# Attention scores of a two-branch layer as f32r products of 24 rows a head instead of f32 products over masked rows

## The edit

Each head gets 32 rows of its own in `terms`: three sets of 8 rows hold q and k in f32r high and low parts (q high with k high, q low with k high, q high with k low, in one order or another), and spare rows hold ones on k's side and the negated maximum's high and low parts on q's side. ScalarE writes the high parts, VectorE the low parts (`low_of`), and DMA puts both on their rows. The same tile serves maxima and exponentials; a half of either is now eight f32r products of 128 columns with a weight load each, and the product with `negrow`, the masked copies `km` and `qm`, and the f32 `q_sb` and `k_sb` are gone. For the maxima the spare rows are still zero on q's side or, in a tile that is used again, are zeroed first by a DMA. The columns of ones in V lie so that the sums of both halves fit one tile of 128 columns; the reciprocal is taken of 128 columns instead of 256, and the sums come by two DMAs instead of one. Several stages stand one slot or half a slot earlier, the first rounds have another order, and ScalarE issues the three large weight loads.

```diff
-        q_sb = sb("q_sb", [P, NP, 2 * P])
-        k_sb = sb("k_sb", [P, NP, 2 * P])
-        qm = sb("qm", [P, 2, R, 2 * P])
-        km = sb("km", [P, NP, R, 2 * P])
-
-
-        v_aug = sb("v_aug", [P, B, H, 32])
+        parts = sb("parts", [P, 2, 4, 2 * P], F32R)
...
+        terms = sb("terms", [P, NT, R, 2, 2 * P], F32R)
...
-        maxrow = sb("maxrow", [2 * H, 2, P], BF16)
-        negrow = sb("negrow", [P, 2, R, P], BF16)
+        maxrow = sb("maxrow", [2 * H, 2, P], F32R)
...
-        l_sb = sb("l_sb", [P, 2, 2 * P])
-        rl = sb("rl", [P, 2, 2 * P])
+        l_sb = sb("l_sb", [P, 2, P])
+        rl = sb("rl", [P, 2, P])
...
-        X_OF = {(2, 0): 2, (3, 0): 3} | {(2 * p + 7, 1): NP + p for p in range(NP)}
-        KQ_OF = {(2, 1): 2, (3, 1): 3} | {(2 * p + 8, 0): NP + p for p in range(NP)}
-        V_OF = {(1, 0): 0, (1, 1): 1, (4, 0): 2, (5, 0): 3} | {(2 * p + 8, 1): NP + p for p in range(NP)}
+        X_OF = {(2, 0): 2, (3, 0): 3} | {(2 * p + 7, 0): NP + p for p in range(NP)}
+        KQ_OF = {(2, 1): 2, (3, 1): 3} | {(2 * p + 7, 1): NP + p for p in range(NP)}
+        V_OF = {(1, 0): 0, (1, 1): 1, (4, 0): 2, (5, 0): 3} | {(2 * p + 8, 0): NP + p for p in range(NP)}
...
+            def take_terms(f, t, which, *parts_of):
+
+                into = terms[t:t + 125:4, f % NT]
+                into = into if which == (0, 1) else into[:, :, which[0], :]
+                lo, hi = parts_of
+                sp.dma_start(into.bitcast(F32), parts[:, f % 2, lo:hi, :].bitcast(F32)).then_inc(terms_in[f % 2], 16)
+
+            def terms_high(f):
+
+                if f < NT:
+                    sp.wait_ge(terms_set, 2 * (f + 1))
                 else:
-                    sp.wait_ge(qm_zero, 1)
-                for r in range(R):
-                    sp.dma_start(qm[r:r + 125:4, f % 2, r, :], q_sb[r:r + 125:4, p, :]).then_inc(qm_in[f % 2], 16)
+                    sp.wait_ge(sk_ready, 4 * (f - NT + 1))
+                    sp.dma_start(terms[3:116:16, f % NT, :, 0, :].bitcast(F32),
+                                 terms[7:120:16, f % NT, :, 0, :].bitcast(F32))\
+                        .then_inc(terms_in[f % 2], 16)
+                sp.wait_ge(k_hi, f + 1)
+                take_terms(f, 0, (1,), 1, 2)
+                sp.wait_ge(q_hi, f + 1)
+                take_terms(f, 0, (0,), 2, 3)
+
+            def terms_low(f):
+                sp.wait_ge(k_lo, f + 1)
+                if f:
+                    take_terms(f, 2, (0, 1), 2, 4)
+                sp.wait_ge(q_lo, f + 1)
+                take_terms(f, 1, (0, 1), 0, 2)
 
             def max_rows(i):
 
                 sp.wait_ge(maxrow_ready, i + 1)
-                if i >= 2:
-                    sp.wait_ge(sk_ready, 2 * (i - 1))
-                else:
-                    sp.wait_ge(row_set, 1)
-                sp.dma_start(negrow[0:113:16, i % 2], maxrow[:, i % 2, :]).then_inc(neg_in[i % 2], 16)
+                _, c = pair_of(i)
+                sp.dma_start(terms[3:116:16, i // 2 % NT, :, 0, c].bitcast(F32), maxrow[:, i % 2, :].bitcast(F32))                    .then_inc(neg_in[i % 2], 16)
 
             def sum_rows(i):
 
                 sp.wait_ge(o_out, i + 1)
                 if i >= 2:
                     sp.wait_ge(rec_done, i - 1)
-                else:
-                    sp.wait_ge(l_set, 1)
-                sp.dma_start(l_sb[0:127:2, i % 2, :], o_sb[1:128:2, i % 2, :]).then_inc(l_in[i % 2], 16)
+                sp.dma_start(l_sb[0:127:2, i % 2, :], o_sb[1:128:2, i % 2, 0:P]).then_inc(l_in[i % 2], 16)
+                sp.dma_start(l_sb[1:128:2, i % 2, :], o_sb[0:127:2, i % 2, P:2 * P]).then_inc(l_in[i % 2], 16)
 
             def gates_out(c):
                 sp.wait_ge(gT_sb, c + 1)
...
-                at(load_weights, {0: 0, 1: 1, 2: 2}.get(n))
+                at(terms_high, SPLIT_AT.get(n))
                 at(max_rows, item_at(n - 1))
-                at(mask_q, QM_OF.get(n))
+                at(terms_low, SPLIT_AT.get(n))
+                at(sum_rows, item_at(n - 3))
...
+            def high_of(src, part, bias, f, done):
+                if f >= 2:
+                    act.wait_ge(*terms_full(f - 2))
                 if f < NP:
-                    act.activation(q_sb[:, p, :], q_bank(f), ACT.Identity, bias=bq_sb).then_inc(q_ready, 1)
-                    act.activation(k_sb[:, p, :], k_bank(f), ACT.Identity, bias=bk_sb).then_inc(k_ready, 1)
+                    act.activation(parts[:, f % 2, part, :], src, ACT.Identity, bias=bias).then_inc(done, 1)
                 else:
-                    act.copy(q_sb[:, p, :], q_bank(f)).then_inc(q_ready, 1)
-                    act.copy(k_sb[:, p, :], k_bank(f)).then_inc(k_ready, 1)
+                    act.copy(parts[:, f % 2, part, :], src).then_inc(done, 1)
+
+            def evac_k(f):
+                high_of(k_bank(f), 1, bk_sb, f, k_hi)
+
...
+                if f == 0:
+
+                    act.wait_ge(terms_set, 2)
+                    act.wait_ge(q_hi, 1)
+                    act.wait_ge(k_lo, 1)
+                    act.dma_start(terms[2:127:4, 0].bitcast(F32), parts[:, 0, 2:4, :].bitcast(F32)).then_inc(terms_in[0], 16)
             for n in range(SLOTS):
-                at(evac_o, item_at(n - 4))
                 evac_round(n - 1, 1)
                 at(exps, item_at(n - 2), 0)
+                at(load_weights, {0: 0, 1: 1, 2: 2}.get(n))
                 at(take_maxrow, item_at(n - 1))
...
-                for n in range(2):
-                    g = 2 * half + n
-                    mm = pe.matmul(s_out[:, 4 * P * n:4 * P * (n + 1)].rearrange("p (r k) -> p r k", r=R),
-                                   q_sb[rows32(g), p, c], km[rows32(g), p, :, c],
-                                   start=not causal, stop=True, skip_group_check=causal)
+                for r in range(R):
+                    for n in range(2):
+                        of = terms[rows32(2 * half + n), i // 2 % NT, r]
...
-                    pe.wait_ge(qm_in[(i // 2) % 2], 64 * (i // 4 + 1))
                 if u:
                     pe.wait_ge(exp_done, u)
                 else:
                     pe.wait_ge(max_done, 4)
-                for n in range(2):
-                    g = 2 * (1 - half) + n
-                    pe.matmul(t_ps[:, 4 * P * n:4 * P * (n + 1)].rearrange("p (r q) -> p r q", r=R),
-                              k_sb[rows32(g), p, c], qm[rows32(g), (i // 2) % 2, :, c], start=True, stop=False)
                 if half == 0:
                     pe.wait_ge(neg_in[i % 2], 16 * (i // 2 + 1))
-                for n in range(2):
-                    g = 2 * (1 - half) + n
-                    mm = pe.matmul(t_ps[:, 4 * P * n:4 * P * (n + 1)], ones_bf[32 * g:32 * g + 17, :],
-                                   negrow[32 * g:32 * g + 17, i % 2].rearrange("p r q -> p (r q)"),
-                                   start=False, stop=True)
+                for r in range(R):
+                    for n in range(2):
+                        of = terms[rows32(2 * (1 - half) + n), i // 2 % NT, r]
+                        at_c = P * (R * n + r)
+                        mm = pe.matmul(t_ps[:, at_c:at_c + P], of[:, 1, c], of[:, 0, c], start=True, stop=True)
                 mm.then_inc(sk_ready, 1)
...
             pe.wait_ge(consts, 1)
-            keep_busy(14)
+            keep_busy(8)
+            round_k(0)
+            keep_busy(2)
+            round_k(1)
+            keep_busy(2)
             pe.wait_ge(consts, 2)
             round_x(0)
-            round_k(0)
             round_q(0)
-            keep_busy(4)
-            scores_for_max(0, 0)
-            round_k(1)
-            scores_for_max(0, 1)
-            keep_busy(5)
+            keep_busy(2)
             round_x(1)
             round_q(1)
-            keep_busy(2)
+            keep_busy(6)
+            scores_for_max(0, 0)
+            scores_for_max(0, 1)
+            keep_busy(3)
...
                 at(probs_v, item_at(n - 3), 0)
+                at(project_o, item_at(n - 5))
+                at(probs_v, item_at(n - 3), 1)
                 front_round(n, 0)
                 at(scores_for_max, item_at(n), 1)
                 at(scores_for_exp, item_at(n - 2), 1)
-                at(probs_v, item_at(n - 3), 1)
                 at(gates_transpose, GATE_T.get(n))
                 for J in EARLY.get(n, ()):
                     ff_block(J)
-                at(project_o, item_at(n - 5))
                 front_round(n, 1)
             for J in range(N_EARLY, NC * NJ):
                 ff_block(J)
...
+            def low_of(src, low, high, bias, f, hi_done, done):
+                dve.wait_ge(hi_done, f + 1)
+                part = parts[:, f % 2, high, :].bitcast(F32)
+                if f < NP:
+                    dve.scalar_tensor_tensor(out=parts[:, f % 2, low, :], in0=src, scalar=bias, in1=part,
+                                             op0=ALU.add, op1=ALU.subtract).then_inc(done, 1)
+                else:
```

(110 more changed lines are left out.)

76 lines of the change are left out of this document (33 added, 43 removed).

## The program it belongs to

```python
# x: (8, 128, 128), ctx: (8, 128, 128), 16 heads of 8, all f32
x = x + cross_attention(layernorm(x), ctx)     # no mask; Wq, bq, Wk, bk, Wv, bv, Wo, bo
xn = layernorm(x)
# dense branch: causal self-attention with 16 heads, then a gated MLP
scores = einsum('bhqd,bhkd->bhqk', q, k) / sqrt(8)
attn = softmax(where(causal, scores, min))
h = xn + rmsnorm((attn @ v) @ wo, attn_norm_w)
dense = h + rmsnorm(silu(h @ w1) * (h @ w3) @ w2, ff_norm_w)
# sparse branch: 8 experts on xn, all computed, the best two weighted
sparse = rmsnorm(sum of topw * (silu(xn @ ew1) * (xn @ ew3)) @ ew2, moe_norm_w)
return x + dense + sparse
```

## Baseline

| | before |
|---|---|
| time, median of 3 runs (lowest to highest) | 195.96 us (195.91 to 196.13) |
| the profiled execution's own time, and its span | 195.85 us, 194.1 us |
| busy of the span: PE, PEld, DVE, ACT, POOL | 168.9, 103.2, 137.3, 97.7, 102.9 us |
| PE and DVE busy, 46 to 64 us (cross, then self items) | 15.50 and 13.08 of 18 us |
| PE and DVE busy, 82 to 100 us (self items) | 16.91 and 15.18 of 18 us |
| PE and DVE busy, 118 to 145 us (last items and MLP blocks) | 25.27 and 23.11 of 27 us |
| PE and DVE busy, 145 to 194 us (MLP blocks alone, then the end) | 40.14 and 25.75 of 49 us |
| chain that ended last, by engine | PE 54%, DVE 19%, POOL 8%, ACT 8%, issue 7%, DMA 2% |

### Profiler output for the unedited kernel

The page is one execution under the profiler, slowest core; times in us unless marked ns, Lnnn a source line. Parts: engine busy times, 40 slices in busy tenths (PEclk is TensorE's granted clock), DMA queues, the critical chain, the costliest instruction groups (busy, mean ns, idle before and its releaser), DMA issues.

```text
span 194.1 us, 3964 instructions
## 1 busy us (share of the span) xinstructions
PE 168.9 (87%) x1399; PEld 103.2 (53%) x1399; DVE 137.3 (71%) x236; ACT 97.7 (50%) x250; POOL 102.9 (53%) x193
## 2 busy tenths in 40 slices
PE   7889989797889897898997698789996999999950
PEld 2334444452354443353442245369985888888840
DVE  6465845399892988886997897779893348874262
ACT  2454497764367544383672655564343364422650
POOL 6800699339988449886463388544578043200122
PEclk9999999999999999999999999999999999999996
DMA  5943410000100001001000056000820000010001
GB/s 174 289 151 145 162 32 17 20 29 25 36 15 22 24 15 44 3 8 39 14 25 24 17 208 246 14 17 3 326 122 0 3 0 2 12 42 3 2 0 54
DMA packets 7748, 11.57 MB, mean 60 GB/s; under 512 B 1776, under 2 KB 6448, under 8 KB 7216
## 3 DMA queue, kind: packets, MB, share of 16 engines
q1 hardware_dynamic: 7440, 10.99, 16.6%
q10 hardware_dynamic: 288, 0.33, 0.6%
HBM read 8.53 MB, written 0.56 MB: 47 GB/s over the span
## 4 chain that ended last, share of the span: by engine, by line
PE 54%; DVE 19%; POOL 8%; ACT 8%; issue 7%; DMA 2%; POOLq 1%; DVEq 0%; ACTq 0%
PE s_ps L816 9%; DVE negmax L1017 8%; DVE rl L1035 4%; PE t_ps L842 4%; PE f_ps L913 4%; PE m_ps L878 3%; PE s_ps L896 3%; PE o_ps L866 3%; PE s_ps L810 3%; PE s_ps L897 3%; PE s_ps L898 3%; PE t_ps L896 3%; PE m_ps L913 2%; PE t_ps L897 2%; PE t_ps L898 2%
## 5 line engine op out<-in xcount | busy, mean ns | idle before, releaser
L1017 DVE TENSOR_REDUCE negmax<-s_ps 128x8 f32<-128x1024 f32 x30 | 36.6, 1220 | 19.6 <-PE s_ps L816 19.2
L623 ACT ACTIVATE probs<-t_ps 128x1024 f32<-128x1024 f32 x32 | 32.9, 1029 | 34.0 <-PE t_ps L848 32.2
L842 PE MATMUL t_ps<-qm,k_sb 32*128 32x512 f32 x128 | 36.1, 639 | 1.1 <-ACT probs L623 1.1
L816 PE MATMUL s_ps<-km,q_sb 32*128 32x512 f32 x120 | 33.8, 640 | 2.1 <-DVE negmax L1017 1.3
L1035 DVE RECIPROCAL rl<-l_sb 128x256 f32<-128x256 f32 x16 | 27.9, 1744 | 0.3 <-DMA l_sb<-o_sb 0.3
L470 POOL TENSOR_TENSOR on<-o_sb,rl 128x256 f32<-128x256 f32 x16 | 11.8, 736 | 23.3 <-DVE rl L1035 23.3
L463 POOL TENSOR_SCALAR_AFFINE_SELECT probs<-probs 128x1024 f32<-128x1024 f32 x16 | 17.6, 1102 | 10.4 <-ACT probs L623 10.3
L866 PE MATMUL o_ps<-probs,v_aug 128*32 128x128 f32 x512 | 20.6, 278 | 0.6 <-issue 0.6
L866 PEld LDWEIGHTS o_ps<-probs,v_aug 128*32 128x32 f32 x512 | 12.3, 109 | 11.7 <-issue 9.2
L456 POOL TENSOR_SCALAR ms<-ss 128x1 f32<-128x1 f32 (+2 forms) x14 | 4.6, 330 | 25.9 <-ACT junk L667 24.4
L1101 DVE TENSOR_TENSOR g_buf<-sil,t_ps 128x512 f32<-128x512 f32 x12 | 8.3, 688 | 10.2 <-ACT sil L662 10.2
(11 more groups left out here) (192 smaller groups left out, 375.0 us busy)
## 6 DMA issues: line engine op xcount, KB each, us to landing
gate_rows<-gates_dram SPq DMA_DIRECT2D x2, 1024.0 KB, 6.3
probs<-gates_dram SPq DMA_DIRECT2D x2, 1024.0 KB, 5.8
qm<-q_sb SPq DMA_DIRECT2D x32, 32.0 KB, 1.8
l_sb<-o_sb SPq DMA_DIRECT2D x16, 64.0 KB, 1.8
gate_w<-in_gate SPq DMA_DIRECT2D x1, 768.0 KB, 7.8
up_w<-in_up SPq DMA_DIRECT2D x1, 768.0 KB, 4.5
down_w<-in_down SPq DMA_DIRECT2D x1, 768.0 KB, 4.6
out<-x_sb SPq DMA_DIRECT2D x4, 128.0 KB, 1.9
```

The source lines that it names most:

```text
L623: act.activation(probs[:, i % 2, P * h:P * (h + 8)], t_ps[:, :], ACT.Exp, scale=SCALE)\
L816: mm = pe.matmul(s_out[:, 4 * P * n:4 * P * (n + 1)].rearrange("p (r k) -> p r k", r=R), q_sb[rows32(g), p, c], km[rows32(g), p, :, c], st ...
L842: pe.matmul(t_ps[:, 4 * P * n:4 * P * (n + 1)].rearrange("p (r q) -> p r q", r=R), k_sb[rows32(g), p, c], qm[rows32(g), (i // 2) % 2, :, c ...
L1017: dve.tensor_reduce(negmax[:, i % 2, 8 * half:8 * (half + 1)], max_bank(u)[:, :].rearrange("p (h k) -> p h k", h=8), AX_X, ALU.max, negate ...
```

## A guess before measuring

The prediction took TensorE to bound the attention, VectorE close behind. Savings of 8 us in the attention, 0 at the start and some 2 us at the end made 10 us less: 186.0 us, range 179.0 to 199.0.

## Timing with the edit

The kernel now needs 3.6% more time.

| | before | after |
|---|---|---|
| time, median (lowest to highest), 4 runs each | 196.05 us (195.91 to 197.46) | 205.38 us (203.27 to 208.70) |
| ratio to the kernel before, 95% interval | | 1.0355 (1.0274 to 1.0436) |
| the profiled execution's own time, and its span | 195.85 us, 194.1 us | 203.39 us, 201.6 us |
| mean granted clock of TensorE over the span | 0.991 | 0.829 |
| first reduction of maxima of item 0 and of item 2 start at | 11.46 and 21.20 us | 16.98 and 25.14 us |

The kernel is slower, and all of the loss has come about by the last reduction of maxima at 123 us: the tail is 1.9 us shorter than before.

What follows compares the result with a forecast made beforehand.

Steps and rivals of the forecast that it cites:

- the sum: Whole kernel: 8 us less in attention, 0 at the start, some 2 us at the end; 10 us less.
- 8 us less for the 32 halves of scores: Attention scores: 11 us saved over 32 halves, counted as 8 because part meets the chain maxima, products, maxima.
- TensorE is the limit there: Sixteen attention items, 16 to 118 us: TensorE 16.17 of 18.00 us busy, VectorE close behind at 15.66.
- The price of the products: Scores, per half: sixteen f32r products of 128 columns at about 0.06 us, 0.95 us where 1.3 us stand.
- the 0.35 us that the forecast counted: Scores: TensorE time saved per half by the f32r products, 11 us over 32 halves.
- The strongest way to the other side: Scores: narrow f32r products cost 0.2 us, two row groups work at once; 1.6 to 1.7 us a half, 203 us; slower 0.27.
- 14 us less by the narrower reciprocal and 5 us back by the low parts: VectorE: halved reciprocal saves 14 us, 16 subtractions of 0.3 us return some 5; VectorE doesn't become the limit.
- The start: First rounds: four km copies traded for one more DMA, about 1.8 us, made up for by the new order: 0.
- The new DMA: Start: one more DMA in trade for four km copies, about 1.8 us by the like of it.
- The end: Kernel's end: half the reciprocal and one slot less of depth give some 2 us.

## Looking back

### Why the prediction was wrong

**What was forecast and what came.** The forecast was 186.0 us, 10 us faster, in a range of 179 to 199; the kernel takes 205.38 us, ratio 1.0355 (1.0274 to 1.0436). The main cause is the granted clock of TensorE. In the kernel before it was 2.4 GHz until the last 4 us; in the kernel after, 68.8 us of the profiled execution passed at 1.2 GHz, nearly all of it in the attention (mean clock 0.74 from 15 to 135 us), and the unchanged products with V went from 20.6 to 26.3 us busy. With four bf16 products of 512 columns added in each slot and eleven in the first rounds, all of them useless, the clock came back to 0.94 in that stretch and the kernel took 194.09 us, ratio 0.989 (0.983 to 0.996): 4.5% less than without them by the ratios, and about 1% less than the kernel before.

**The step that failed** is a term that the sum did not have: the granted clock, whose fall it put at nothing. It took every duration from rows at full clock and carried them over to a kernel that gives TensorE much less to do. It counted 8 us less for the 32 halves of scores. From item 2's first reduction of maxima to the last reduction the kernel before takes 92.4 us, the kernel after 97.9 us: 5.5 us more. That TensorE is the limit there fits the rows of before (16.17 of 18.00 us busy); the conclusion that less work must then be faster did not hold: the engine that was the limit lost work that had kept its clock up. With the four added products a slot, some 0.9 us of useless work in each, the stretch takes 90.8 us, so how much of the 8 us a steady clock alone would give is open. Nothing in the rows of before warned of a fall, but the forecast had a reason to ask, since it took a third of a microsecond and more out of each of 32 halves and left the reductions of maxima between them where they were.

**The price of the products** was right in direction and too cautious in size. Forecast were 0.95 us for sixteen f32r products of 128 columns where 1.3 us stood; to the next stage they take 0.62 us at full clock, 1.17 us at half clock. At full clock they start 28 ns apart, but within one row group the next starts 0.11 to 0.16 us later (63.17, 63.33, 63.45, 63.56 us): it is the four groups side by side that make the rate. The Trainium skill, in the page "TensorE: Matmul & The Clock Gate", section "Wait — 56ns, not 53.3ns?", gives a floor of about 25 ns from start to start, however small the matmul; the 28 ns here lie just above it, and no run shows that the floor set them. The stage thus gives back about twice the 0.35 us that the forecast counted, and takes more work off TensorE than it thought.

**The strongest way to the other side** gave 203 us, near the measured time, but by a mechanism that did not occur: 0.2 us for each narrow product, and only two of the four row groups at work. Sixteen products that start within 0.42 us rule out the first. The second is half seen only with f32 in place of f32r: there ten passes for the maxima go ahead before those for the exponentials join, a half takes 1.65 us, and the kernel 215.28 us.

**VectorE.** Forecast were 14 us less by the narrower reciprocal and 5 us back by the low parts. Measured are 12.8 us less, and 16 subtractions of 0.41 to 0.48 us, 7.1 us. Its busy time fell from 137.3 to 129.0 us. Right in the main, and it did not show in the time: VectorE waited 25.9 us for the products of the maxima, 19.2 us in the kernel before.

**The start** was put at 0 and lost 3.9 us: item 2's first reduction starts at 25.14 instead of 21.20 us. Item 0's starts 5.5 us later (16.98 instead of 11.46 us), for the new order puts the rounds of both pairs and six products of filler (`keep_busy`, results not used), 2.66 us and nearly all at half clock, ahead of the first scores. The new DMA was priced at 1.8 us from one of 32 KB; it moves 256 KB. It took 7.2 us for the second pair, for the change had also moved the load of gate_w from 4.8 us to 13.5 us, next to that of up_w, 1.5 MB together and right ahead of it. With these loads moved away again, on top of the added products, it took 2.5 us, and the interval between items 1 and 2 went from 5.9 to 3.6 us. At half clock TensorE's own work ended a microsecond later still than the landing, so the landing held the start only where the clock was kept up.

**The pairs.** The sum held no landing inside the attention. With the clock held up, the last low parts of four pairs land 2.4 to 4.3 us after their issue and the first item of the pair waits for them. With those DMAs left out (scores from the high parts alone) the median went from 194.09 to 190.10 us, best 186.59; at about equal clocks the difference is 2.4 us. So the landings are a part of the 8 us between the 194.09 us of a kept clock and the 186.0 us forecast. The added products are another, with 4% of the span in the chain of waits; the rest is not shown.

**The end** was put at some 2 us; from the last reduction of maxima to the end of the span it is 78.6 us after 80.5. Right.

What stays open: what the kernel would take at full clock throughout without added work, since every run with a steady clock had some; and which of the work that the diff removed the clock needed. With the score products read as f32, the same in number and width, the clock was back at 0.93 from 15 to 135 us, so it was not their number or width alone that lowered it.

### What to carry to other kernels

- Where a change takes work off TensorE in a stage that other engines pace, ask for the granted clock before adding up the gain: here a product stage half as long at full clock made the kernel 3.6% slower, and useless products in the gaps made it 4.5% faster again. A few of them were better than many: 194.09 us with four a slot, 197.05 us with eight.
- A transfer that comes between a value's making and its use is priced by its own size and by the transfers of its time, not at the median of another: 1.8 us for 32 KB became 2.4 to 4.3 us for 256 KB in the pairs and 7.2 us beside 1.5 MB of loads.

### What the runs showed of the hardware

- TensorE's clock fell to 1.2 GHz without any long wait: the longest single wait of the engine in the kernel after was 1.9 us, once, and the profile shows it busy for 15.30 of 18.00 us in a stretch at a mean clock of 0.59. With the low parts' DMAs left out and useless products added, the same wait was 2.1 us and the clock stayed up for 12 us after it. The Trainium skill, page "TensorE: Matmul & The Clock Gate", section "Why this matters for your kernels", names idle gaps between bursts of matmuls as what to avoid against a fall of the clock; no wait seen here is as long as the gaps it names, and the clock fell all the same.
- Products of different row groups start out of program order, by the start times in the profile. The eight products of the maxima come first in the program, then the eight of the exponentials, which use the other two row groups; the timeline has them alternate, 55.01, 55.13, 55.28, 55.38 us and so on. The Trainium skill, same page, section "Packing small matmuls", says that matmuls start and end strictly in program order; the trace differs, and the trace decides.
- Four f32 products of 128 columns with their own weight loads cost more than one of 512: from the first to the next stage the sixteen narrow ones of a half took 1.65 us, the four wide ones 0.97 us and 1.28 us with the two bf16 ones behind them, all at full clock.
